# Linear attention and a top-2 mixture of experts: attention in pairs of tiles, and nine expert blocks placed ahead of the last attention work

**Profile.** How to read it: one execution, slowest core, us unless ns; L and a number is a source line. 1 busy time by engine, 2 the same in 40 slices (tenths; PEclk the granted TensorE clock), 3 DMA queues, 4 the chain that set the end, 5 groups by cost and what they waited for, 6 DMA issues and landing times.

```text
span 385.9 us, 6975 instructions
## 1 busy us (share of the span) xinstructions
PE 322.0 (83%) x2001; PEld 224.0 (58%) x2002; DVE 207.2 (54%) x564; ACT 135.4 (35%) x270; POOL 135.8 (35%) x184
## 2 busy tenths in 40 slices
PE   0799999999997779530289999999999999999970
PEld 0476777788776547320156666666666666666640
DVE  2477667676867588763034444544444544444530
ACT  1446666666456256120022222222222222222210
POOL 4811112321226357477103333333333333333331
PEclk9999999999999655555599999999999999999995
DMA  5764534222103253226303333333333333333231
GB/s 191 247 218 151 167 113 145 70 68 99 66 0 116 80 181 129 82 97 224 93 25 42 58 65 62 58 57 63 59 56 56 56 56 56 60 62 61 30 37 17
DMA packets 28897, 34.45 MB, mean 89 GB/s; under 512 B 3456, under 2 KB 23696, under 8 KB 28880
## 3 DMA queue, kind: packets, MB, share of 16 engines
q1 hardware_dynamic: 20096, 23.05, 19.3%
q0 software_dynamic: 7392, 9.85, 15.1%
q10 hardware_dynamic: 1392, 1.34, 1.1%
HBM read 21.17 MB, written 13.05 MB: 89 GB/s over the span
## 4 chain that ended last, share of the span: by engine, by line
PE 74%; DMA 6%; DVE 6%; POOL 5%; issue 4%; ACT 2%; SPq 1%; POOLq 1%; DVEq 0%; ACTq 0%
PE bank L1038 39%; PE bank L885 12%; PE bank L992 5%; PE bank L1054 4%; POOL sent L451 4%; PE bank L878 3%; PE bank L883 2%; PE bank L907 2%; PE bank L1029 2%; DMA out<-room 2%; DMA sent<-rows,slots_i 2%; PE bank L990 1%; DMA bcol<-in_L_attn_bo 1%; PE bank L928 1%; DVE w_lo L641 1%
## 5 line engine op out<-in xcount | busy, mean ns | idle before, releaser
L1038 PE MATMUL bank<-w_hi,room 128*128 x624 | 157.5, 328 | 3.8 <-issue 1.7
L495 POOL DMA_INDIRECT out<-room x39 | 60.4, 1550 | 134.0 <-DMA out<-room 93.6
L1038 PE MATMUL bank<-w_lo,room 128*128 x312 | 102.1, 327 | 0.0
L1038 PEld LDWEIGHTS bank<-w_hi,room 128*128 128x128 f16 x624 | 61.2, 98 | 41.2 <-issue 6.7
L598 ACT ACTIVATE room<-bank 128x512 f16<-128x512 f32 x39 | 23.3, 597 | 103.4 <-PE bank L1054 103.4
L844 DVE SCALAR_TENSOR_TENSOR room<-bank,room 128x512 f32<-128x512 f32 x39 | 27.0, 692 | 58.0 <-PE bank L1038 58.0
L596 ACT ACTIVATE room<-bank 128x512 f32<-128x512 f32 x39 | 23.3, 597 | 51.5 <-PE bank L1038 51.5
L1038 PEld LDWEIGHTS bank<-w_lo,room 128*128 128x128 f16 x312 | 30.6, 98 | 16.0 <-issue 0.6
L885 PE MATMUL bank<-wcat,xT 128*128 128x256 f32 x128 | 37.7, 418 | 0.0
L852 DVE TENSOR_TENSOR room<-bank,room 128x512 f16<-128x512 f32 x39 | 27.0, 691 | 18.7 <-ACT room L598 18.7
L451 POOL DMA_INDIRECT sent<-rows,slots_i x32 | 32.3, 1011 | 9.0 <-issue 9.0
(11 more groups left out here) (149 smaller groups left out, 417.0 us busy)
## 6 DMA issues: line engine op xcount, KB each, us to landing
stage<-in_L_ffn_w_kernel SPq DMA_DIRECT2D x16, 512.0 KB, 3.8
room<-sent SPq DMA_DIRECT2D x39, 136.0 KB, 2.1
stage<-in_L_ffn_wo_kernel SPq DMA_DIRECT2D x8, 512.0 KB, 4.3
room<-in_L_attn_x SPq DMA_DIRECT2D x4, 512.0 KB, 6.7
out<-x SPq DMA_DIRECT2D x16, 128.0 KB, 3.6
sent<-padrows SPq DMA_DIRECT2D x5, 136.0 KB, 2.9
out<-room POOLq DMA_INDIRECT x39, 3.8
sent<-padrows ACTq DMA_DIRECT2D x4, 136.0 KB, 2.8
```

What stands on the lines that cost most here:

```text
L495: g.indirect_dma_start(out, bass.IndirectOffsetOnAxis(blk[slot][:, TOK:TOK + 1].bitcast(i32), 0), ys[slot], None, compute_op=ALU.add).then ...
L1038: mm = m.matmul(dst, l, r, start=(n == 0), stop=(n == last))
```

**Old kernel.**

| what | value |
|---|---|
| time, median of 3 runs (lowest to highest) | 392.04 us (390.15 to 393.71) |
| the profiled execution's own time | 388.12 us |
| its span | 385.9 us |
| TensorE busy (share of the span) | 322.0 us (83%) |
| VectorE, ScalarE, GpSimd busy | 207.2, 135.4, 135.8 us |
| mean granted TensorE clock, as a share of full speed | 0.905 |

**Task.**

```python
h = layernorm(x)
q = k = elu(h @ Wqk + bqk)                 # 16 heads of 16
v, u = silu(h @ Wv + bv), silu(h @ Wu + bu)
kv = einsum('bhnd,bhne->bhde', k, v)       # one sum over the 512 tokens of a batch
o = einsum('bhnd,bhde->bhne', q, kv)       # no softmax
o = layernorm(o, ln_g, ln_b)
x = x + (u * o) @ Wo + bo

z = layernorm(x)
w, idx = top_k(z @ gate, 2)                # 8 experts, softmax over the two
inter = silu(z @ w0[e]) * (z @ w1[e])      # 256 -> 512, every expert in the reference
x = x + sum over the chosen e of w_e * (inter @ wo[e])   # 512 -> 256
```

**Patch.**

- Attention works on 8 pairs of tiles (256 rows), one pair per step. The bank of a pair from the attention product on (`pPost`) is used by all of its later stages in turn; x, q and so on are turned for two tiles at a time.
- The normalisation of the input moves from ScalarE to GpSimd (`normalise_x`), as does that of the second layer norm (`z_rows`, written straight into the rows that are sent) and the lower bound of the elu (`e_low`). Rows are sent as float32 and are cut into high and low parts after they come back, on ScalarE and VectorE.
- When two batches (8 tiles) are routed and sent, `early_table` lays out `EARLY` = 9 full blocks of them. They do not wait for the other 8 tiles. Blocks 0 to 4 are woven with the last attention work of pairs 5 to 7 (attention product, output projection, gate, routing of batches 2 and 3); blocks 5 to 8 follow, then the second table and the remaining 30 blocks.
- The blocks' intermediate tiles are single (they were double), and reside in the weight staging room.

```diff
+    PAIRS = TILES // 2
+    EARLY = -(-(TOP * (T // 2) - EXPERTS * (P - 1)) // P)
+    LATE = BLOCKS - EARLY
...
-    for n in range(QR):
-        sp.wait_ge(s_sent[n], 16 * TOP * TILES // QR)
-    for j in range(SL):
-        load(j, j)
-    with sp.Fori(0, (BLOCKS - SL) // SL) as k:
+    store(5)
+    sp.wait_ge(s_table, 1)
+    for n in range(QR):
+        sp.wait_ge(s_sent[n], 16 * TOP)
+    for j in range(SL):
+        load(j, j)
+    store(6)
+    sp.wait_ge(s_added, 16)
+    load(6, 0)
+    store(7)
...
+    sp.wait_ge(s_padoff, 1)
+    for e in range(EXPERTS):
+        off = sp.value_load(padoff_i[0:1, e:e + 1], min_val=0, max_val=SPARE - P)
+        sp.dma_start(sent[bass.ds(off, P), :], padrows[:, :]).then_inc(s_pad, 16)
+    sp.wait_ge(s_table, 2)
+    sp.wait_ge(s_spare, 32)
+    for n in range(QR):
+        sp.wait_ge(s_sent[n], 16 * TOP * TILES // QR)
+    sp.wait_ge(s_pad, 16 * EXPERTS)
+    with sp.Fori(0, TURNS) as k:
+        for r in range(SL):
+            sp.wait_ge(s_added, 16 * (SL * k + EARLY + r - SL + 1))
+            load(SL * k + EARLY + r, (EARLY + r) % SL)
+    for j in range(LOOPED, BLOCKS):
+        sp.wait_ge(s_added, 16 * (j - SL + 1))
+        load(j, j % SL)
...
-        if live(i + 1):
-            act.wait_ge(s_rs1, 3 * ((i + 1) // PER + 1))
-            a.activation(xn[:, (i + 1) % 2, :], xall[:, i + 1, :], ACT.Identity, scale=rs1[:, i + 1:i + 2],
-                         bias=nm1[:, i + 1:i + 2]).then_inc(s_xn, 1)
+    def normalise_x(a):
+        pool.wait_ge(s_rs1, a + 1)
+        if a > 0:
+            pool.wait_ge(s_XT, a)
+        for t in range(2):
+            i = 2 * a + t
+            g.tensor_scalar(xn[:, t * E:(t + 1) * E], xall[:, i, :], rs1[:, i:i + 1], nm1[:, i:i + 1],
+                            ALU.mult, ALU.add).then_inc(s_xn, 1)
...
+    def e_low(s):
+        pool.wait_ge(s_exp, s + 1)
+        g.tensor_scalar(eq[:], eq[:], 1.0, 0.0, ALU.min, ALU.max).then_inc(s_low, 1)
...
+    def z_rows(c):
+        pool.wait_ge(s_mv3, 2 * c + 2)
+        g.tensor_scalar(ve3[:], mv3[:, :, 1], 1.0, EPS, ALU.mult, ALU.add).then_inc(s_ln3, 1)
+        g.tensor_scalar(ng3[:], mv3[:, :, 0], -1.0, 1.0, ALU.mult, ALU.mult).then_inc(s_ln3, 1)
+        pool.wait_ge(s_ln3, 3 * c + 2)
+        g.tensor_tensor(rs3[:], ve3[:], neghalf[:, 0:2], ALU.pow).then_inc(s_ln3, 1)
+        pool.wait_ge(s_ln3, 3 * c + 3)
+        for t in range(2):
+            r = (2 * c + t) % QR
+            if 2 * c + t >= QR:
+                pool.wait_ge(s_sent[r], 16 * TOP)
+            g.tensor_scalar(rows[:, r, 0:E], x2[:, c % 2, t * E:(t + 1) * E], ng3[:, t:t + 1], rs3[:, t:t + 1],
+                            ALU.add, ALU.mult).then_inc(s_z, 1)
+    for s in range(PAIRS):
+        if live(s - 3):
+            z_rows(s - 3)
+        e_low(s)
+        if live(s + 1):
+            normalise_x(s + 1)
+        if live(s - 2):
+            scale(s - 2)
+        if s == 5:
+            send(0, (0, 1))
+        if s == 6:
+            send(0, (2, 3))
+        if s == 7:
+            send(1, range(PER))
+        if live(s + 2):
+            ln1_scale(s + 2)
...
+    z_rows(5)
+    scale(6)
+    scale(7)
+    pool.wait_ge(s_store[0], 16 * 2)
+    pool.wait_ge(s_store[1], 16 * 2)
+    add_block(0, 0, True)
+    z_rows(6)
+    z_rows(7)
+    add_block(1, 1, False)
+    send(2, (0, 1))
+    add_block(2, 2, False)
+    send(2, (2, 3))
+    add_block(3, 3, False)
+    add_block(4, 4, False)
+    send(3, range(PER))
+    for j in range(5, EARLY):
+        add_block(j, j % SL, False)
+    for n in range(2):
+        pool.wait_ge(s_store[n], 16 * PAIRS // 2)
+    pool.wait_ge(s_spare, 32)
+    with pool.Fori(0, TURNS) as k:
+        for r in range(SL):
+            add_block(SL * k + EARLY + r, (EARLY + r) % SL, False)
...
+    for s in range(PAIRS):
+        if live(s - 3):
+            residual(s - 3)
+            row_stats(s - 3)
+        low(chunks_at(s, 0))
+        b = routed_in(s - 1)
+        if b is not None:
+            complete(b)
+        if live(s - 2):
+            take_stats(s - 2)
+        elu(s)
+        low(chunks_at(s, 1))
+        silu_v(s)
+        low(chunks_at(s, 2))
+        silu_u(s)
+        if live(s - 3):
+            logits(s - 3)
+        if live(s - 2):
+            times_u(s - 2)
+        if s % 2 == 1:
+            cut_kv(s // 2)
+        if s == PAIRS - 1:
+            early_table()
+        b = routed_in(s)
+        if b is not None:
+            choose(b)
+        if live(s + 2):
+            ln1_stats(s + 2, (s + 2) // 2 + 1)
...
+    residual(5)
+    rows_low(0)
+    row_stats(5)
+    take_stats(6)
+    take_stats(7)
+    gated(0)
+    rows_low(1)
+    inter_low(0)
+    taken_early()
+    gated(1)
+    rows_low(2)
+    logits(5)
+    weigh(0, 0)
+    times_u(6)
+    inter_low(1)
+    times_u(7)
+    choose(2)
+    residual(6)
+    row_stats(6)
+    gated(2)
+    rows_low(3)
+    residual(7)
+    row_stats(7)
+    weigh(1, 1)
+    inter_low(2)
+    complete(2)
+    gated(3)
+    rows_low(4)
+    weigh(2, 2)
+    logits(6)
+    inter_low(3)
+    logits(7)
+    choose(3)
+    gated(4)
+    rows_low(5)
+    pads()
+    weigh(3, 3)
+    inter_low(4)
+    complete(3)
+    late_table()
...
+    def project(dst, lhs, w, c0_, done_):
+        for t in range(2):
+            d = dst[:, t * E:(t + 1) * E]
+            m.matmul(d, ones16[0:3, 0:P], bias3[:, c0_:c0_ + E], start=True, stop=False)
+            for k in range(KT):
+                mm = m.matmul(d, lhs[:, k, t, :], w[:, k, :], start=False, stop=(k == KT - 1))
+        mm.then_inc(done_, 1)
...
+    def project_u(s):
+        if s == 0:
+            pe.wait_ge(s_wA[2], 16)
+        else:
+            pe.wait_ge(s_u, s)
+        for c in range(KT):
+            dst = pU[:, c * 2 * P:(c + 1) * 2 * P]
+            c0_ = 2 * E + c * P
+            m.matmul(dst, bias3[:, c0_:c0_ + P], ones16[0:3, :], start=True, stop=False)
+            for k in range(KT):
+                mm = m.matmul(dst, wcat[:, k, c0_:c0_ + P], xT[:, k].rearrange("p t c -> p (t c)"),
+                              start=False, stop=(k == KT - 1))
+        mm.then_inc(s_U, 1)
...
+    turn_x(0)
+    for s in range(PAIRS):
+        project_q(s)
+        b = routed_in(s - 1)
+        if b is not None:
+            ranks(b)
+            if b == 1:
+                counts(b)
+        if live(s - 2):
+            attend(s - 2)
+        project_v(s)
+        if live(s - 3):
+            turn_z(s - 3)
+        project_u(s)
+        if live(s - 2):
+            turn_o(s - 2)
+        if live(s - 3):
+            gate_product(s - 3)
+        turn_q(s)
+        add_kv(s)
+        if live(s + 1):
+            turn_x(s + 1)
+        if live(s - 2):
+            wo_product(s - 2)
+    def turn_rows(j, slot, uses):
+        pe.wait_ge(s_blk[slot], 16 * uses)
+        for k in range(KT):
+            mm = m.transpose(pXB[:, k * P:(k + 1) * P], blk[slot][:, k * P:(k + 1) * P], ident[:])
+        mm.then_inc(s_XB, 1)
...
-    pe.wait_ge(s_table, 1)
-    pe.wait_ge(s_wlo, NCH * EXPERTS)
-    turn_rows(0, 0, 1)
-    step(0, 0, 1, None, expert_of(0), False, head=True)
-    with pe.Fori(0, (BLOCKS - 3) // SL) as k:
+    pe.wait_ge(s_qT, PAIRS)
+    pe.wait_ge(s_table, 1)
+    turn_rows(0, 0, 1)
+    attend(6)
+    attend(7)
+    pe.wait_ge(s_wlo, NCHUNK)
+    pe.wait_ge(s_u, PAIRS)
+    e0 = expert_of(0)
+    up(0, e0)
+    turn_z(5)
+    turn_rows(1, 1, 1)
+    turn_inter(0)
+    e1 = expert_of(1)
+    up(1, e1)
+    gate_product(5)
+    turn_o(6)
+    turn_rows(2, 2, 1)
+    down(0, e0)
+    turn_o(7)
+    turn_inter(1)
+    wo_product(6)
+    e2 = expert_of(2)
+    up(2, e2)
+    wo_product(7)
+    turn_rows(3, 3, 1)
+    ranks(2)
+    down(1, e1)
+    turn_inter(2)
+    turn_z(6)
+    e3 = expert_of(3)
+    up(3, e3)
+    gate_product(6)
+    turn_z(7)
+    turn_rows(4, 4, 1)
+    down(2, e2)
+    turn_inter(3)
+    gate_product(7)
+    e4 = expert_of(4)
+    up(4, e4)
+    turn_rows(5, 5, 1)
+    ranks(3)
+    counts(3)
+    down(3, e3)
+    turn_inter(4)
+    def step(j, slot, uses, e_last, e, last):
+        up(j, e)
+        if not last:
+            turn_rows(j + 1, (slot + 1) % SL, uses)
+        down(j - 1, expert_of(j - 1) if e_last is None else e_last)
+        turn_inter(j)
+    e_last = e4
+    for j in range(5, EARLY):
+        e = expert_of(j)
+        step(j, j % SL, (j + 1) // SL + 1, e_last, e, False)
+        e_last = e
+    pe.wait_ge(s_table, 2)
+    with pe.Fori(0, TURNS) as k:
+        e_last = None
+        for r in range(SL):
+            j = EARLY + r
+            e = expert_of(SL * k + j)
+            step(SL * k + j, j % SL, k + (j + 1) // SL + 1, e_last, e, False)
+            e_last = e
+    e_last = None
+    for j in range(LOOPED, BLOCKS):
+        e = expert_of(j)
+        step(j, j % SL, (j + 1) // SL + 1, e_last, e, j == BLOCKS - 1)
+        e_last = e
+    down(BLOCKS - 1, e_last)
```

(214 more changed lines are left out.)

1013 lines of the change are left out of this document (416 added, 597 removed).

**After the run.** New time over old: 1.0251, so slower.

| | before | after |
|---|---|---|
| time, median (lowest to highest) | 392.62 us (390.15 to 393.71, 4 runs) | 399.91 us (397.56 to 402.4, 4 runs) |
| ratio to before, 95% interval | | 1.0251 [1.0173, 1.0328] |
| span of the profiled execution | 385.9 us | 398.2 us |
| TensorE busy | 322.0 us | 329.5 us |
| first exponential of q | 16.7 us (one tile) | 18.9 us (a pair) |

The kernel became slower: by 7.3 us or 1.9% by the medians, by 2.5% by the ratio, whose whole interval lies above 1. Each ratio in this document compares only the faster executions of two kernels, those within 1.5% of the fastest. The profiled execution of the kernel before took 388.12 us, 4.5 us less than its median here, so the two spans lie 12.3 us apart.

The account below looks back on a forecast made before the run. TensorE was taken to bound attention and blocks, with nine blocks filling the gap between. Start 12, steps 102, splits and GpSimd 7, woven work 11, blocks and end 195, table, loads and stalls 10: stated as 339, predicted 340 us, range 322 to 362.

Parts of the forecast that it names:

- 7 for VectorE's splits and GpSimd's wide operations: Attention steps: up to three weight chunks split a step, 1.2 us each, plus unpriced full-width GpSimd operations; 7 us for both.
- 10 for table, first loads and stalls: Table, first loads and in-order stalls in the woven part: 10 us.
- 12.8 were forecast: Attention: 8 steps, each pair costing two tiles of 6.4 us on TensorE, so 12.8 us a step, 102 us together.
- the start and one step: Beginning of the kernel and one attention step: 12 us start, 12.8 us for a step.
- TensorE seldom idles, so the clock should stay up: Whole changed kernel: nine blocks fill the gap where TensorE was busy 36.9 of 71 us at clock 0.55 and 0.61.
- 53 us for blocks 0 to 8 with their woven work: Between attention steps and block 9: nine blocks of 4.6 us plus 11 us of woven attention work, 53 us.
- I charge nothing more for block 9: Last pair to second table, with eight scatters: about 40 us, hidden behind 53 us of blocks 0 to 8.
- The blocks keep their pace with single buffers: All 39 blocks and the end: 195 us, unchanged by single buffers, as the other engines are half idle there.
- The strongest way to the other side: GpSimd's wide operations stretch steps to 17 us, weave stalls, clock halves, block 9 awaits scatters: 398 us; slower, chance 0.03.

**Why the prediction was wrong.**

Forecast was 340 us, from a sum of TensorE's own times and 17 us for everything else: 7 for VectorE's splits and GpSimd's wide operations, 10 for table, first loads and stalls. The kernel took 399.91 us, against 392.62 before.

**The main cause: the attention steps took 19.1 us a pair where 12.8 were forecast.** From the first exponential of q to the last, seven steps take 133.5 us; at 12.8 they would take 90. Of the 44 us between, 22 came from what stood in the queues of VectorE and GpSimd, for which the sum had 7 us: the same seven steps took 111.1 us after two edits. In steps 2, 3, 5 and 7 VectorE stands before a weight split whose input ScalarE makes last in the step, with the factor for the output projection behind it in its queue. TensorE waited 15.8 us for that factor in four waits. With this one split put behind the factor the kernel took 386.8 us as the median of ten executions, 13 us less, and 380.5 us as the median of the three within 1.5% of the fastest, 19 us less. With the input's normalisation also back on ScalarE it took 375.2 us, 4.3% faster than the kernel before. With that second edit alone it was 393.1 us, 7 us less. So the two together gave 24.7 us; whether that is more than the sum of the parts depends on which executions of the first edit are taken, and is not shown. It is more than the 7 us by which the kernel became slower: with these two edits the same change is a gain. The other 22 us of the 44 are the first step (6) and a pace of the full steps that was too short (16), both below.

The whole span of 398.2 us is 61 us longer than the sum's terms, which give 337. These seven steps have 44 us of it. The time up to the first exponential and that from the last one to block 0's rows came to 41 us, against 25 for the start and one step: 16 more. Blocks 0 to 8 took 13 us more and the rest 4, and the 17 us that the sum had set aside go off.

**"TensorE seldom idles, so the clock should stay up": this step failed.** In four steps it idles 3.3 to 4.2 us at a time, and then groups of four products that take 1.13 us at the full clock take up to 2.08, which is the lower level of 1.2 GHz. With 32 useless transposes in each of the four waits, at the same lateness of VectorE, they took 1.13 us again and the kernel 391.1 us: 8.8 us less, though it does more work. So the fall of the clock had a price beside the idle time itself. With the split alone moved, a wait of 1.97 us was left in a step, and in the profiled execution the clock fell behind it; with both edits it was at most 1.1 us, and the clock was 1.00 over 90 us. The Trainium skill, "TensorE: Matmul & The Clock Gate", HAM oscillation, describes this pattern, a kernel whose clock falls in the wait of every turn, so that the next products start slow each time; here the trace agrees, with 2.08 us against 1.13 behind each of the longest waits.

**The pace of 12.8 us a pair was mis-sized even for TensorE alone.** It was the average of 15 tiles, of which the first ones carry no post-processing. With it the kernel before took 7.5 us a tile, as its exponentials of q show, so 15.0 a pair:

```profile
75.22 0.38 ACT L560 ACTIVATE eq<-bank 128x256 f32<-128x256 f32 x1 [1.34 <-PE bank L885]
82.75 0.38 ACT L560 ACTIVATE eq<-bank 128x256 f32<-128x256 f32 x1 [1.35 <-PE bank L885]
90.27 0.38 ACT L560 ACTIVATE eq<-bank 128x256 f32<-128x256 f32 x1 [1.35 <-PE bank L885]
```

With both edits (the split behind the factor, the input's normalisation on ScalarE) a full step takes 16.3 us on average: about the 15.0, and a wait of some 1 us. In the pair version post-processing begins in the third step, so nearly all steps have it. Steps 2 to 6 took 79.9 us then, 16 us more than at 12.8.

**Start.** The first step took 18.7 us from one exponential to the next, 6 us over the forecast pace. VectorE stood 11.6 us for the second normalisation's gain and offset, which it needs two steps later, ahead of the first splits that free the staging room. With that wait moved to the end of the step, on top of the two edits, the next exponential came 5.4 us earlier.

**GpSimd's full-width operations, charged by a guess as part of 7 us.** Their own price is small, 0.55 us for 128x256 float32. But GpSimd's small operation at the head of its chain, on 128x2 elements, took 1.07 us and not 0.19 in five of its eight executions, each time when it started during a weight split on VectorE:

```profile
135.15 1.19 DVE L716 SCALAR_TENSOR_TENSOR w_lo<-stage,w_hi 128x1024 f16<-128x1024 f32 x1
135.32 1.07 POOL L461 TENSOR_SCALAR ve<-mv 128x2 f32<-128x2 f32 x1 [3.76 <-DVE mv L781]
...
136.47 0.19 POOL L462 TENSOR_SCALAR ng<-mv 128x2 f32<-128x2 f32 x1
```

It ends 0.05 us after the split. The chain on GpSimd is then z's statistics, the elu's bound, the input's normalisation and the scale of the attention's output, in one queue, and TensorE waits for the last. The Trainium skill, "SBUF — State Buffer", section SBUF: two separate sides, has a rule that fits: a VectorE operation with two SBUF inputs and a GpSimd operation that reads SBUF take a shared pair of ports by an exclusive lock, and the loser waits for the whole instruction; the trace agrees with it in these rows.

**Between the steps and block 9.** Forecast were 53 us for blocks 0 to 8 with their woven work and 10 us for table, loads and stalls, 63 in all; from block 0's turned rows to block 9's it took 66.4 us. Ahead of block 0 TensorE waited another 5.0 us for its rows (9.1 us once the steps were short, as GpSimd's eight scatters of batch 1 then end the chain). A wait of 3.0 us in block 5 is again an order on VectorE: its queue has the whole table of the late blocks ahead of the product that TensorE needs next. The first row is from the kernel after, the second from the one with both edits:

```profile
221.58 1.12 PE L1176 MATMUL bank<-ident,stage 128*128 128x128 f32 x4 [2.96 <-DVE stage L924]
```

```profile
197.13 0.65 PE L1176 MATMUL bank<-ident,stage 128*128 128x128 f32 x4 [2.96 <-DVE stage L924]
```

After the same wait the clock was 0.50 over the next 6 us in the first kernel, and 1.00 in the second.

"I charge nothing more for block 9" was wrong by 4.2 us: the last batch's eight scatters stood behind an addition whose rows came late. With the scatters issued first, on top of the two edits, that wait fell from 5.9 to 1.2 us.

**What held.** The blocks keep their pace with single buffers: from block 9 to the end it is 157.2 us against 154.3, and 1.7 of these 2.9 us lie in the first of these blocks; from block 10's rows to the last block's the two kernels take 130.0 and 129.4 us. The strongest way to the other side was named nearly to the microsecond (398 us: steps of 17 us, a halved clock, late scatters), but with GpSimd as its engine and 3% as its chance; that its time was met is in part luck, as its steps were 2 us too short. GpSimd's normalisation alone was worth 7 us; the larger single part, 13 to 19 us, was an order in VectorE's queue that could be read from the diff. The sum itself was also added wrongly: its terms give 337, not 339.

What stays open: how much of the 9 us wait ahead of block 0 and of the 3 us behind the late table could still be had, which was not tried, and why the clock fell after some waits of 2 to 3 us and not after others.

**What to carry to other kernels.**

When a stage is rewritten, go through each engine's program in order and ask of every wait what stands behind it: here a prefetch that nobody needed soon stood ahead of the one value that TensorE was waiting for. A wait of a few microseconds on TensorE can cost itself and then the half-speed products behind it: here a kernel whose long waits were filled with useless work was faster than one with empty waits, and one without the waits faster still. A pace taken as an average over steps with different work says nothing of the step that carries all of it: take it from the fullest steps.

**What the runs showed of the hardware.**

- TensorE's clock fell after waits of 4.2 us (four float32 products of 256 columns in 2.08 us against 1.13), and stayed at 1.00 over 90 us in a kernel whose waits were at most 1.1 us a step. Between the two it varied: it fell after a wait of 1.97 us in one kernel, but not after one of 2.48 us in another. After the same wait of 2.96 us it fell in two of seven kernels. 128 useless matmuls in four waits made the kernel 8.8 us faster.
- A GpSimd operation on 128x2 elements took 0.19 us alone and 1.07 us when it met a VectorE operation with two SBUF inputs of 128x1024; the small power operation took up to 1.79 us against 0.70.
- GpSimd needed 0.55 us for a scale and shift of 128x256 float32, ScalarE 0.59 us; two in a row took 1.09 us on either.
